# K and Q weights packed by output chunk, eight normalised tiles, and casts spread over two blocks, in a pre-norm attention and feed-forward kernel

**Profiler page.** The page is one execution under the profiler, slowest core; times in us unless marked ns, Lnnn a source line. Parts: engine busy times, 40 slices in busy tenths (PEclk is TensorE's granted clock), DMA queues, the critical chain, the costliest instruction groups (busy, mean ns, idle before and its releaser), DMA issues.

```text
span 1721.6 us, 24272 instructions; the slowest of 8 cores (1705.6 to 1721.6 us)
## 1 busy us (share of the span) xinstructions
PE 1257.5 (73%) x5760; PEld 412.6 (24%) x5760; DVE 1465.2 (85%) x2496; ACT 1260.9 (73%) x1353; POOL 671.4 (39%) x730
## 2 busy tenths in 40 slices
PE   2666378767986788658888788668874987578658
PEld 1211122222322222212222223112220322122223
DVE  4599489998899799998999699998999989999671
ACT  3598588787877778678878678688967887787411
POOL 3111013193325723382324823382329323662433
PEclk9788689989999799959999899869996998779679
DMA  8699897532454125413642125412442253213532
GB/s 219 169 154 146 170 129 190 114 83 105 172 140 109 63 100 172 109 38 123 199 120 74 62 99 198 118 37 106 165 105 68 74 193 102 74 49 118 150 100 98
DMA packets 159399, 207.15 MB, mean 120 GB/s; under 512 B 124768, under 2 KB 126816, under 8 KB 146272
## 3 DMA queue, kind: packets, MB, share of 16 engines
q1 hardware_dynamic: 154144, 186.73, 35.9%
q0 software_dynamic: 5120, 18.88, 8.9%
HBM read 172.02 MB, written 37.75 MB: 122 GB/s over the span
## 4 chain that ended last, share of the span: by engine, by line
issue 36%; DVE 22%; PE 17%; ACT 10%; DMA 8%; POOL 4%; DVEq 1%; another core or an unknown queue 0%; SPq 0%; POOLq 0%; ACTq 0%
PE pacc L504 13%; ACT srow L627 9%; DVE srow L522 7%; DVE srow L526 5%; PE sg L448 4%; DMA wbuf<-wscr 3%; DMA hscr<-hb 3%; DVE x_r L606 2%; DVE tmp L611 2%; DVE tmp L600 2%; DVE st L541 1%; DVE st L542 1%; DMA wbuf<-wpk 1%; POOL xkT L756 1%; POOL optT L798 1%
## 5 line engine op out<-in xcount | busy, mean ns | idle before, releaser
L627 ACT ACTIVATE srow<-srow,nm 128x2048 f32<-128x2048 f32 x512 | 1021.9, 1997 | 261.0 <-DVE srow L526 259.9
L522 DVE TENSOR_SCALAR_CACHE_REDUCE srow<-sg 128x1024 f32<-128x1024 f32 x512 | 619.0, 1220 | 104.2 <-ACT srow L627 53.0
L526 DVE TENSOR_SCALAR_CACHE_REDUCE srow<-sg,nm 128x1024 f32<-128x1024 f32 x512 | 640.3, 1280 | 52.5 <-PE sg L448 51.9
L448 PE MATMUL sg<-kb,qb 64*128 64x512 bf16 x2048 | 360.6, 432 | 308.8 <-DVE srow L526 188.8
L504 PE MATMUL pacc<-wbuf,optT 128*128 128x512 bf16 x1024 | 263.2, 405 | 38.2 <-DMA wbuf<-wscr 26.7
L504 PE MATMUL pacc<-hT,wbuf 128*128 128x512 bf16 x768 | 199.6, 407 | 21.1 <-ACT kb L662 9.4
L504 PE MATMUL pacc<-xkT,wbuf 128*128 128x512 bf16 x608 | 166.9, 426 | 55.5 <-ACT tmp L677 21.0
L448 PEld LDWEIGHTS sg<-kb,qb 64*128 64x128 bf16 x2048 | 68.5, 96 | 579.3 <-issue 579.3
L804 POOL TENSOR_TENSOR x_r<-tmp,x_r 128x512 f32<-128x512 f32 x64 | 81.4, 1272 | 282.3 <-DVE tmp L611 282.3
L721 POOL TENSOR_SCALAR rs_t<-mv 128x1 f32<-128x1 f32 x64 | 14.3, 223 | 364.4 <-DVE mv L544 363.5
L504 PEld LDWEIGHTS pacc<-wbuf,optT 128*128 128x128 bf16 x1024 | 96.0, 102 | 200.7 <-issue 117.9
(11 more groups left out here) (60 smaller groups left out, 1003.5 us busy)
## 6 DMA issues: line engine op xcount, KB each, us to landing
wbuf<-wscr SPq DMA_DIRECT2D x95, 1024.0 KB, 6.0
x_r<-x_in SPq DMA_DIRECT2D x50, 512.0 KB, 8.0
out_tm<-x_r SPq DMA_DIRECT2D x64, 256.0 KB, 2.6
wscr<-wpk POOLq DMA_DIRECT2D x14, 1024.0 KB, 18.1
x_ln<-x_in SPq DMA_DIRECT2D x8, 512.0 KB, 19.0
hscr<-hb SPq DMA_DIRECT2D x16, 256.0 KB, 20.2
srow<-x_in SPq DMA_DIRECT2D x6, 512.0 KB, 17.1
hscr<-kb SPq DMA_DIRECT2D x8, 256.0 KB, 4.1
```

Of the source, the lines that this page charges most:

```text
L448: mm = e.matmul(sg[(2 * n + ab) % 3][:, h * 512:(h + 1) * 512], qb[r0:r0 + 64, qo:qo + 128], kb[r0:r0 + 64, ko + h * 512:ko + (h + 1) * 51 ...
L522: e.tensor_scalar(s_rows(r, 0), src, 1.0, BIG, op0=OP.mult, op1=OP.min, accum_out=col).then_inc(s_row, 1)
L526: e.tensor_scalar(s_rows(r, 1), src, 1.0, nm[:, (r % 4) * 2:(r % 4) * 2 + 1], op0=OP.mult, op1=OP.min, accum_out=col).then_inc(s_row, 1)
L627: e.activation(srow[:, o:o + 2048], srow[:, o:o + 2048], AF.Exp, bias=nm[:, (r % 4) * 2 + 1:(r % 4) * 2 + 2], scale=-1.0, accum_out=zb[:, ...
```

**Starting point.**

| what | value |
|---|---|
| time, median of 3 | 1721.02 us (1720.39 to 1726.88) |
| profiled execution | 1723.12 us, slowest core's span 1721.6 us |
| spans of the 8 cores | 1705.6 to 1721.6 us |
| busy, share of the span | PE 73%, DVE 85%, ACT 73%, POOL 39% |
| DMA queues, share of 16 engines | q1 (hardware) 35.9%, q0 (GpSimd's, casts and first weights) 8.9% |
| in the first 360 us | q1 35.5%, q0 42.4% |
| wscr<-wpk (cast), issue to landing | 14 times, 1024 KB, median 18.1 us |
| hscr<-hb (store of a normalised tile) | 16 times, 256 KB, median 20.2 us |
| wbuf<-wscr (weight half) | 95 times, 1024 KB, median 6.0 us |
| wbuf<-wpk (first chunk of a weight half) | 2 times, 256 KB, median 26.4 us |

**Reference program.**

```python
# x: (16, 2048, 1024) f32
h = layernorm(x)
q, k, v = split((h @ w_in.T + b_in).reshape(b, l, 16, 192), 3, axis=-1)
att = softmax(einsum('blhd,bmhd->blmh', q, k) / 8, axis=2)
opt = einsum('blmh,blhd->blhd', att, v)      # sum over m of att only
x = x + opt.reshape(b, l, d) @ w_out.T + b_out

h = layernorm(x)
prev = h shifted by one token (zero first)
xr = mu_r * h + (1 - mu_r) * prev
xk = mu_k * h + (1 - mu_k) * prev
out = x + sigmoid(xr @ W_r.T) * (square(relu(xk @ W_k.T)) @ W_v.T)
```

**Change tried.**

- K, Q and F halves are packed so that the 128 output columns of one chunk lie together (4 KB of f32 in a partition's row). The first chunk of K and of Q is loaded by the first two instructions of GpSimd, before its wait for the constants.
- In the head the first K group comes after tile 5 and no longer after tile 3; the others move too.
- Normalised tiles 8 to 31 use eight buffers in the part of kb that belongs to later K slots, with eight store semaphores.
- Seven casts are issued in block 0, at every eighth step, and seven in block 1, at every fourth step from its start.
- The last weight half of the tail, G (7, 1), is loaded into the third score row once all exponentials are done, and not into a slot of wbuf.

```diff
--- before.py
+++ after.py
@@ -47,8 +47,8 @@
             put(8 * d + 4, "grp", "Q", 0, d + 1, 0)
         for d in range(8):
             put(56 + d, "grp", "Q", 1, d, 0)
-        for i in range(14):
-            put(4 * i + 3, "cast", CAST_ORDER[i])
+        for i in range(7):
+            put(8 * i + 3, "cast", CAST_ORDER[i])
         for t in range(6):
             put(0, "xl", 16 + t)
         for t in range(16):
@@ -62,6 +62,8 @@
             for d in range(8):
                 put(54 + d, "grp", "Q", w + 1, d, 0)
         if w == 1:
+            for i in range(7):
+                put(4 * i, "cast", CAST_ORDER[7 + i])
             put(0, "hT", HR, 1, 1, w)
             put(8, "hT", 0, 1, 0, w)
             for c in range(4):
@@ -141,10 +143,10 @@
                 order.append(("xl", n - 1 + HEAD))
         if n >= 2:
             order.append(("turn", n - 2))
-            if (n - 2) % 4 == 3:
-                add(("grp", "K", 0, 0, (n - 2) // 4))
-            if n - 2 == 7:
-                add(("grp", "Q", 0, 0, 0))
+            for at, g in ((5, ("K", 0, 0, 0)), (7, ("Q", 0, 0, 0)), (9, ("K", 0, 0, 1)),
+                          (12, ("K", 0, 0, 2)), (15, ("K", 0, 0, 3))):
+                if n - 2 == at:
+                    add(("grp",) + g)
     for w in range(NWIN):
         at = window_groups(w)
         for i in range(64):
@@ -234,8 +236,12 @@
             mixwait[item] = (pe_done[HX], pe_done[HR])
             for key in [k for k, v in hbuf.items() if v[0] in (HX, HR)]:
                 del hbuf[key]
-    out = [("wfirst", 0), ("wfirst", 1)]
+    out = []
     by_group = {}
+    loads[-1] = (loads[-1][0], 3, -1)
+    for label in gno:
+        if label[:3] == ("G", 7, 1):
+            wslot[label] = (3, 1)
     for n, (q, i, g) in enumerate(loads):
         if g >= 0:
             by_group.setdefault(g, []).append(n)
@@ -248,6 +254,8 @@
             out.append(("wload", 1))
         if item == ("score", 2, 0):
             out.append(("wload", 2))
+        if item == ("alpha", 7):
+            out.append(("wload", len(loads) - 1))
         if item[0] == "grp":
             g += 1
             for n in by_group.get(g, []):
@@ -317,10 +325,10 @@
     s_m7 = sem("scaled_made_dve")
     s_head = [sem("x_head%d" % i) for i in range(HEAD)]
     s_x = [sem("x_loaded%d" % i) for i in range(6)]
-    s_w = [sem("w_loaded%d" % i) for i in range(3)]
+    s_w = [sem("w_loaded%d" % i) for i in range(4)]
     s_wd = [sem("w_cast_in%d" % i) for i in range(3)]
     s_cast = [sem("w_cast%d" % i) for i in range(14)]
-    s_hst = [sem("h_stored%d" % i) for i in range(4)]
+    s_hst = [sem("h_stored%d" % i) for i in range(8)]
     s_tr = [sem("h_turned%d" % i) for i in range(4)]
     s_hT = [sem("hT_loaded%d" % i) for i in range(4)]
     s_opt = [sem("opt_turned%d" % i) for i in range(4)]
@@ -352,19 +360,19 @@
         return BF[g % 2], g // 2 + 1
 
     norm_no, tr_cnt, st_cnt = {}, {}, {}
-    ntr, nst = [0] * 4, [0] * 4
+    ntr, nst = [0] * 4, [0] * 8
     hb_free, tr_of, st_of = {}, {}, {}
     for item in order:
         if item[0] in ("ln1", "ln2"):
             n = len(norm_no)
             norm_no[item] = n
-            hb_free[n] = (ntr[n % 4], nst[n % 4])
+            hb_free[n] = ntr[n % 4]
             if item[0] == "ln2":
                 ntr[n % 4] += 1
                 tr_of[n] = ntr[n % 4]
             if item[0] == "ln1" and item[1] >= 8:
-                nst[n % 4] += 1
-                st_of[n] = nst[n % 4]
+                nst[n % 8] += 1
+                st_of[n] = nst[n % 8]
     x_cnt, xs_n = {}, [0] * 6
     for item in order:
         if item[0] == "xl":
@@ -378,16 +386,24 @@
             xs_n[2 + item[2]] += 1
             x_cnt[item] = (2 + item[2], xs_n[2 + item[2]])
 
-    n_direct = [sum(1 for ld in loads[:N_DIRECT] if ld[1] == i) for i in range(3)]
+    n_direct = [sum(1 for ld in loads[:N_DIRECT] if ld[1] == i) for i in range(4)]
 
     def ln1_x(n):
 
         i, cnt = x_cnt[("xl", n)]
         return (head_x[i], s_head[i], 16 * cnt) if n < 16 else (xs[i][:, :], s_x[i], 16 * cnt)
 
-    def wt(label, m, lo, n):
-        o = wslot[label][0] * 4096 + m * 512 + lo
-        return wbuf[:, o:o + n]
+    def w_cols(label, m):
+
+        o = wslot[label][0] * 4096 + (label[2] % 4) * 1024 + m * 128
+        return wbuf[:, o:o + 128]
+
+    def w_rows(label, m):
+
+        o = wslot[label][0] * 4096 + m * 512
+        if wslot[label][0] == 3:
+            return srow[:, 4096:6144].bitcast(BF16)[:, m * 512:(m + 1) * 512]
+        return wbuf[:, o:o + 512]
 
     def s_rows(r, mh):
         o = (r % 3) * 2048 + mh * 1024
@@ -399,8 +415,8 @@
 
     def hb_tile(n):
 
-        if 8 <= n < 16:
-            return kb[:, 16384 + (n - 8) * 1024:16384 + (n - 7) * 1024]
+        if 8 <= n < 32:
+            return kb[:, 16384 + (n % 8) * 1024:16384 + (n % 8 + 1) * 1024]
         return hb[:, (n % 4) * 1024:(n % 4 + 1) * 1024]
 
     def tb(i):
@@ -495,12 +511,12 @@
                 po = pacc[g % 2][:, :]
                 for m in range(8):
                     if what in ("K", "Q"):
-                        lhs, rhs = wt(label, m, (b % 4) * 128, 128), src[:, m * 512:(m + 1) * 512]
+                        lhs, rhs = w_cols(label, m), src[:, m * 512:(m + 1) * 512]
                     elif what == "F":
-                        lhs, rhs = wt(label, m, (b % 4) * 128, 128), xkT[:, m * 512:(m + 1) * 512]
+                        lhs, rhs = w_cols(label, m), xkT[:, m * 512:(m + 1) * 512]
                     else:
                         t = {"V": hts[hready[label][0]] if what == "V" else None, "O": optT, "R": xrT, "G": optT}[what]
-                        lhs, rhs = t[:, m * 512 + c * 128:m * 512 + (c + 1) * 128], wt(label, m, 0, 512)
+                        lhs, rhs = t[:, m * 512 + c * 128:m * 512 + (c + 1) * 128], w_rows(label, m)
                     mm = e.matmul(po, lhs, rhs, start=(m == 0), stop=(m == 7))
                 mm.then_inc(s_grp, 1)
 
@@ -638,12 +654,13 @@
                 src = ln1_x(item[2])[0] if item[1] == "ln1" else xr_[item[3]]
                 if 4 <= n < 8:
                     e.wait_ge(s_turn, n - 3)
-                elif 16 <= n < 20:
-                    e.wait_ge(s_turn, n - 11)
-                if n >= 20 and hb_free[n][0]:
-                    e.wait_ge(s_tr[j], 16 * hb_free[n][0])
-                if n >= 20 and hb_free[n][1]:
-                    e.wait_ge(s_hst[j], 16 * hb_free[n][1])
+                elif 16 <= n < 24:
+                    e.wait_ge(s_turn, n - 7)
+                    e.wait_ge(s_hst[n % 8], 16 * st_of[n - 8])
+                elif 24 <= n < 32:
+                    e.wait_ge(s_hst[n % 8], 16 * st_of[n - 8])
+                elif n >= 36:
+                    e.wait_ge(s_tr[j], 16 * hb_free[n])
                 e.wait_ge(s_rstd, 3 * n + 3)
                 e.activation(hb_tile(n), src[:, :], AF.Identity,
                              bias=rs_t[:, 4 * j + 2:4 * j + 3], scale=rs_t[:, 4 * j + 1:4 * j + 2]).then_inc(s_norm, 1)
@@ -653,8 +670,8 @@
                 g = gno[label]
                 if what == "K":
                     if a == 1 and b < 4:
-                        for j in range(4):
-                            e.wait_ge(s_hst[j], 32)
+                        for j in range(8):
+                            e.wait_ge(s_hst[j], 48)
                     if a == 1 and b >= 4:
                         e.wait_ge(s_sc, 4 * pair_no(3, b - 4, 3) + 4)
                     e.wait_ge(s_grp, g + 1)
@@ -688,20 +705,18 @@
 
     @block.gpsimd
     def _(e):
+        for n in range(2):
+            q, i, g = loads[n]
+            e.dma_start(wbuf[:, i * 4096:i * 4096 + 1024], wpk[q, :, 0:1024]).then_inc(s_w0[i], 16)
         e.memset(half_neg[:, :], -0.5).then_inc(s_ini, 1)
         e.memset(bass.AP(h2T, 15, [[8 * 528, 128], [528, 8]]), 0.0).then_inc(s_prev, 1)
         e.wait_ge(s_const, 32)
         e.tensor_scalar(bq8[:, :], cols[:, 8:16], -0.125, None, op0=OP.mult).then_inc(s_ini, 1)
         for item in order:
             kind = item[0]
-            if kind == "wfirst":
+            if kind == "wload" and item[1] < 2:
                 q, i, g = loads[item[1]]
-                e.dma_start(wbuf[:, i * 4096:(i + 1) * 4096].rearrange("p (m c) -> p m c", m=8)[:, :, 0:128],
-                            wpk[q, :, :].rearrange("p (m c) -> p m c", m=8)[:, :, 0:128]).then_inc(s_w0[i], 16)
-            elif kind == "wload" and item[1] < 2:
-                q, i, g = loads[item[1]]
-                e.dma_start(wbuf[:, i * 4096:(i + 1) * 4096].rearrange("p (m c) -> p m c", m=8)[:, :, 128:512],
-                            wpk[q, :, :].rearrange("p (m c) -> p m c", m=8)[:, :, 128:512]).then_inc(s_wd[i], 16)
+                e.dma_start(wbuf[:, i * 4096 + 1024:(i + 1) * 4096], wpk[q, :, 1024:4096]).then_inc(s_wd[i], 16)
             elif kind == "wload" and item[1] < N_DIRECT:
                 q, i, g = loads[item[1]]
                 if g >= 0:
@@ -828,8 +843,12 @@
```

(18 more changed lines are left out.)

**Outcome.** Change in run time: -1.6%.

The changed kernel takes 1695.69 us (1691.89 to 1697.38, 4 runs), the kernel before 1722.92 us in 4 runs beside it: a ratio of 0.9837, 95% interval 0.9809 to 0.9864, or about 28 us less. The profiled execution took 1695.19 us, its slowest core (7) spans 1693.7 us, the others 1672.1 to 1693.6 us.

The account below looks back on a forecast made before the run. The prediction took DVE to bound the kernel in the scores. Gains of 21 + 7 + 3.5 us less 7 us made 24.5 us, so 1721 would become about 1696 us, between 1680 and 1711 us in 8 cases of 10.

Parts of the forecast that it names:

- Block 0: 21 us forecast: In block 0's scores, DVE keeping 36.59 of 40 us busy gives back 17 us from 160 to 200 us, about 4 after.
- the ring: In block 0, ScalarE waits for a tile's store, 48.97 us in the chain; eight tiles give it twice as long.
- Its second reason: In block 0, half the casts leave, so DMA queues are shorter; shares the 21 us gain, with no size of its own.
- The start of the kernel: 7 us forecast: In the head, TensorE's 7.0 us wait for the first weight chunk goes, as it is issued earlier in 4 KB pieces.
- The cost in block 1: 7 us forecast: In block 1's first third, seven casts share the DMA engines and delay a weight load: 11 us possible, 7 us counted.
- a weight half that takes 18.1 us under the casts: In block 1, a load of 6.88 us that a K group needs might take as long as a cast, 18.1 us.
- The end: 3.5 us forecast: In the tail, 3.5 us of waiting for a weight half go.

**Why the prediction was right in its sum, and where its steps were not.**

- **Two things make the gain: the earlier first score, 15.1 us, and half of the casts leaving block 0, 20.8 us there less 9.4 us paid back in block 1, in the mean of the cores.** With 14 casts in block 0 and a ring of four put back, so that only the new head and tail were left, the kernel still took 0.9891 of the time before, about 19 us less; the whole change takes 0.9837, about 28 us less. The ring of eight tiles gave nothing that was measured.
- **Block 0: 21 us forecast, 20.8 us measured.** The prediction began with the ring: ScalarE waits for a store to land before it writes the next of four tiles, and with eight tiles a store has twice as long. That step failed. Its second reason, that with half the casts gone the queues are shorter, is the one that holds. With the 14 casts back in block 0 and eight tiles kept, block 0 took 215.4 us in the mean of the cores; with seven casts and a ring of four it took 196.4 us; with both parts of the change 196.1 us; before 216.9 us. The late store was a sign of full DMA queues: between 72 and 245 us the DMA share was 0.88 before and 0.64 after. With 14 casts in the block the stores took 20 to 28 us whatever the ring, and where eight tiles took the wait for them away, DVE waited 15.5 us for a load of x instead. With seven casts the stores landed in 6.4 to 7.2 us, and four tiles were enough.
- **The start of the kernel: 7 us forecast, 15.1 us measured.** The prediction counted TensorE's wait of 7.0 us for the first weight chunk, and gave the new place of the first K and Q groups nothing. With the old packing and the late issue alone put back, the first score began at 62.2 us and not 55.2 us, 7.0 us later. With the old order alone put back it began at 66.7 us, 11.5 us later, though the chunks were early. Against the 70.3 us before, the packed early chunks alone give 3.6 us and the new order alone 8.1 us; together they give 15.1 us. So to take a wait of 7.0 us away was worth 3.6 us in the old order, and the agreement with 7.0 us in the new one is partly luck. In the old order a group right behind the fourth tile waits for ScalarE's copy of it and stops the transposes behind it, after every four tiles.
- **The cost in block 1: 7 us forecast, 9.4 us in the mean and 14.6 us on the slowest cores.** The casts cause it: with them back in block 0, block 1 took 193.1 us against 202.9. The prediction had a K group wait for a weight half that takes 18.1 us under the casts. That load took 9.25 us on the slowest core, and the group behind it is one of the O projection. TensorE did wait for weight halves longer than before, 5.1 us in block 1 and not 3.4 in the mean of the cores. The larger new wait is one that the prediction did not have, for DMA transposes: 5.3 us in the mean, none before. SyncE is held by the issue of a transpose that meets the casts (16.36 us for the one that loads a block of normalised tokens into xrT, 6.78 us before), and the transposes of the attention output into optT and the next weight loads wait in order behind it. In the change and two of its variants, cores held 12.15, 16.36, 29.89 and 34.48 us there took 195.3, 209.6, 223.2 and 223.2 us for block 1, though the order is not strict: one held 17.96 us took 206.1 us. With that load moved out of the casts' way, SyncE was held up to 20.60 us in the optT transposes behind it, block 1 still took 203.3 us, and TensorE waited for optT on some cores and up to 9.4 us for a weight half on another. The Trainium skill, DMA: Bandwidth & Descriptors, section "Issuing engines are not separate DMA queues", says that DMAs of all issuing engines interleave on the same 16 DMA engines, and the trace agrees: with the casts issued by GpSimd beside them, SyncE's transfers take longer. It adds that the time to initiate a DMA is "usually small relative to the DMA itself"; for the transposes here it is not, 16.36 us of the 28.2 us from issue to landing.
- **The end: 3.5 us forecast, 2.6 us in the mean of the cores.** The wait for the last weight half is gone. No run tried this part alone.
- **The sum.** 21 + 7 + 3.5 - 7 = 24.5 us were forecast. In the means of the cores the profile gives 20.8 + 15.1 + 2.6 - 9.4 = 29.1 us, and the slowest cores differ by 27.9 us. That the forecast time came so close is in part luck: the gain of the order, which it left out, and the cost in block 1, which it put too low, partly offset each other.
- **Which core ends last.** Before, the cores differed in block 0, which took 213.2 to 223.6 us. After the change block 0 is the same on all cores, 195.6 to 196.5 us, but block 1 goes from 195.3 to 209.6 us, and the core with the longest block 1 is the slowest. The slowest core's span was 7.8 us above the mean of the eight before and is 9.0 us above it after.

What stays open is why SyncE is held in a transpose beside the casts, how the cost in block 1 divides between the transposes and the weight loads, and whether another place for the seven casts would avoid it. No run tried these.

**What to carry to other kernels.**

When the chain of waits names a late store, look at the DMA share and at the landing times of its neighbours before giving it more buffers: with the queues full here, the deeper ring only moved the wait to the next transfer, and taking traffic out of the stretch was what helped. Look at what the moved traffic lands beside: the casts met DMA transposes, whose issue then held SyncE for 12 to 34 us with everything in order behind it, and nearly half of what block 0 had gained was paid back. Try, in a pipeline over tiles, to put a group of matmuls a tile or two behind the copies that it needs, since the tiles behind it wait as well; here that was worth 8.1 us or more of a start of 70 us.

**What the runs showed of the hardware that was not expected.**

The issue of a DMA transpose is not a short instruction: SyncE was held 6.0 to 9.5 us by one of a 512 x 1024 bf16 block on the eight cores of the kernel before, with no casts beside it, and 11.94 to 34.48 us with them. And 256 KB of weights in f32 took 26.4 us to land as 512-byte pieces and 9.8 us as 4 KB pieces issued a few microseconds earlier, both beside the head's loads of x; with the order of the head kept at the new one it was 26.8 against 9.8 us, so the order is not the reason.
